# A graph layer with a fused 30-step FFN: extra work of a trip laid over other steps

## The diff under test

It moves work between the steps of a trip, and joins one instruction to another:

- The comparison of the one-hots becomes `g_mark`, in steps 0 and 8; the product `g_hot` stays in 1 and 9. The second tile's scalars go from step 8 to 5. In a step the tail and x pieces now come ahead of the one-hots.
- B's tail goes from steps 3, 4, 4, 5 (transpose, copy, multiply, read) to 4, 5, 6, 7; A's tail stays.
- The second tile of x goes from steps 6, 7, 7, 8 (transpose, copy, multiply, sum) to 8, 9, 9, 10. Its statistics go from 9 to 12, its norm from 11 to 14; the first tile's statistics from 3 to 4 and its norm from 5 to 6.
- The variance of a row tile of x is written in a fifth column of the `ve` of the quad whose power POOL takes next, and one power over five columns replaces `rs` and `x_rs`.
- `f_var` stands ahead of `f_sum` (`f_end`) and not behind it. It waits for the statistics that DVE has just issued.

```diff
@@ -88,8 +88,9 @@
...
 MUL_LAG = 2
-SCALARS_AT, HOT_AT = (0, 8), (1, 9)
-A_TAIL, B_TAIL = 10, 2
+SCALARS_AT, MARK_AT, HOT_AT = (0, 5), (0, 8), (1, 9)
+A_SUMMED, B_SUMMED = 10, 2
+A_TAIL, B_TAIL = (11, 12, 12, 13), (4, 5, 6, 7)
 assert B_FIRST + len(G_B) == SLOTS
@@ -149,7 +150,8 @@
...
 PROBES = 2 * (SIDES - 1)
-X_AT = (0, 6)
+X_AT = ((0, 1, 1, 2), (8, 9, 9, 10))
+X_STATS_AT, X_NORM_AT = (4, 12), (6, 14)
 BY_ACT = {True: (0, 1, 2), False: (0, 1)}
@@ -340,8 +340,8 @@
...
-        ve = [sb(f"ve{q}", [128, QT]) for q in range(QUADS)]
-        rs = [sb(f"rs{q}", [128, QT]) for q in range(QUADS)]
+        ve = [sb(f"ve{q}", [128, QT + 1]) for q in range(QUADS)]
+        rs = [sb(f"rs{q}", [128, QT + 1]) for q in range(QUADS)]
@@ -627,16 +627,15 @@
...
 
-            def x_rstd(i):
-                rstd(x_rs[0:R], x_ve[0:R], 1, "x_variance", i + 1, "x_rstd")
-
-
-            def f_rstd(n, q):
+            def f_rstd(n, q, x=None):
                 tiles = unit_tiles(n)
...
                     pool.wait_ge(S("stats"), n + 1)
-                    pool.tensor_scalar(ve[q][0:R], st[q][0:R, :, 2], 1.0 / D, EPS, ALU.mult, ALU.add).then_inc(S("variance"), 1)
-                rstd(rs[q][0:R, 0:tiles], ve[q][0:R, 0:tiles], tiles, "variance", n + 1, "rstd")
+                    pool.tensor_scalar(ve[q][0:R, 0:QT], st[q][0:R, :, 2], 1.0 / D, EPS, ALU.mult, ALU.add).then_inc(S("variance"), 1)
+                if x is not None:
+                    pool.wait_ge(S("x_variance"), x + 1)
+                wide = tiles + (x is not None)
+                rstd(rs[q][0:R, 0:wide], ve[q][0:R, 0:wide], wide, "variance", n + 1, "rstd")
 
@@ -674,13 +673,10 @@
...
-                    for e in range(2):
-                        if xx and s == X_AT[e] + 4:
-                            x_rstd(t * 2 + e)
...
-                        f_rstd(n + 3, (s + 3) % QUADS)
+                        f_rstd(n + 3, (s + 3) % QUADS, t * 2 + X_STATS_AT.index(s - 1) if xx and s - 1 in X_STATS_AT else None)
@@ -864,13 +860,13 @@
...
-                    if xx and s == X_AT[0] + 1:
+                    if xx and s == X_AT[0][1]:
...
-                    if xx and s == B_TAIL + 2:
+                    if xx and s == B_TAIL[1]:
...
-                    if xx and s == X_AT[1] + 1:
+                    if xx and s == X_AT[1][1]:
...
-                    if g and s == A_TAIL + 2:
+                    if g and s == A_TAIL[1]:
@@ -1077,7 +1073,7 @@
...
 
-            def g_hot(j):
+            def g_mark(j):
 
@@ -1085,6 +1081,10 @@
...
                                 ALU.is_equal).then_inc(S("hot_marked"), 1)
+
+            def g_hot(j):
+
+                e = j % 2
                 dve.wait_ge(S("hot_marked"), j + 1)
@@ -1173,13 +1173,15 @@
...
 
-            def x_var(i):
+            def x_var(i, n, q):
                 dve.wait_ge(S("x_mean"), i + 1)
-                v.tensor_scalar(x_ve[0:R], x_mv[0:R, 1:2], EPS, None, ALU.add).then_inc(S("x_variance"), 1)
-
-            def x_norm(i, at):
-                dve.wait_ge(S("x_rstd"), i + 1)
-                v.tensor_scalar(h_next[0:R, bass.ds(at, 1), :].rearrange("p t f -> p (t f)"), x_1[0:R], x_mv[0:R, 0:1], x_rs[0:R, 0:1],
+                at = unit_tiles(n)
+                v.tensor_scalar(ve[q][0:R, at:at + 1], x_mv[0:R, 1:2], EPS, None, ALU.add).then_inc(S("x_variance"), 1)
+
+            def x_norm(i, at, n, q):
+                dve.wait_ge(S("rstd"), n + 1)
+                by = unit_tiles(n)
+                v.tensor_scalar(h_next[0:R, bass.ds(at, 1), :].rearrange("p t f -> p (t f)"), x_1[0:R], x_mv[0:R, 0:1], rs[q][0:R, by:by + 1],
                                 ALU.subtract, ALU.mult).then_inc(S("x_normed"), 1)
@@ -1302,34 +1305,34 @@
...
                         f_low(n + 1, 1 - b)
-                    if g:
-                        for e in range(2):
-                            if s == SCALARS_AT[e]:
-                                g_scalars(t * 2 + (EARLY_G + e))
-                            if s == HOT_AT[e]:
-                                g_hot(t * 2 + (EARLY_G + e))
-                    if xx and s == B_TAIL:
+                    if xx and s == B_SUMMED:
                         g_copy(t * 2 + (EARLY_G - 1))
-                    if g and s == A_TAIL:
+                    if g and s == A_SUMMED:
                         g_copy(t * 2 + EARLY_G)
-                    if xx and s == B_TAIL + 3:
+                    if xx and s == B_TAIL[3]:
                         g_read(t * 2 + (EARLY_G - 1), xb_use(t, 1), g_x[0:R], g_out[1][0:R])
-                    if g and s == A_TAIL + 3:
+                    if g and s == A_TAIL[3]:
                         g_read(t * 2 + EARLY_G, xb_use(t, 3), g_x[0:R], g_out[0][0:R])
-                    if xx:
-                        for e in range(2):
-                            if s == X_AT[e] + 2:
-                                x_sum(t * 2 + e, e, xb_use(t, 2 * e))
-                            if s == X_AT[e] + 3:
-                                x_stats(t * 2 + e)
-                                x_mean(t * 2 + e)
-                                x_var(t * 2 + e)
-                            if s == X_AT[e] + 5:
-                                x_norm(t * 2 + e, u * 2 + e)
+                    for e in range(2):
+                        if xx and s == X_AT[e][3]:
+                            x_sum(t * 2 + e, e, xb_use(t, 2 * e))
+                        if xx and s == X_STATS_AT[e]:
+                            x_stats(t * 2 + e)
+                            x_mean(t * 2 + e)
+                            x_var(t * 2 + e, n + 4, (s + 4) % QUADS)
+                        if xx and s == X_NORM_AT[e]:
+                            x_norm(t * 2 + e, u * 2 + e, n + 2, (s + 2) % QUADS)
+                        if g and s == SCALARS_AT[e]:
+                            g_scalars(t * 2 + (EARLY_G + e))
+                        if g and s == MARK_AT[e]:
+                            g_mark(t * 2 + (EARLY_G + e))
+                        if g and s == HOT_AT[e]:
+                            g_hot(t * 2 + (EARLY_G + e))
                     if not (last and s + 3 >= SLOTS):
...
                         f_stats(n + 4, (s + 4) % QUADS)
+                        f_var(n + 4, (s + 4) % QUADS)
                     if end and s + QUADS >= SLOTS:
@@ -1337,8 +1340,6 @@
...
                         f_sum(n + QUADS, q, product(b, unit_tiles(n)))
-                    if not (last and s + 4 >= SLOTS):
-                        f_var(n + 4, (s + 4) % QUADS)
 
@@ -1554,24 +1555,24 @@
...
-                        if s == X_AT[0] + 1:
+                        if s == X_AT[0][2]:
...
-                        if s == B_TAIL + 2:
+                        if s == B_TAIL[2]:
...
-                        if s == X_AT[1] + 1:
+                        if s == X_AT[1][2]:
...
-                        if s == X_AT[0]:
+                        if s == X_AT[0][0]:
...
-                        if s == B_TAIL + 1:
+                        if s == B_TAIL[0]:
...
-                        if s == X_AT[1]:
+                        if s == X_AT[1][0]:
...
-                        if s == A_TAIL + 2:
+                        if s == A_TAIL[2]:
...
-                        if s == A_TAIL + 1:
+                        if s == A_TAIL[0]:
```

More of the change, by code:

```diff
@@ L321, in build @@
         x_mv = sb("x_mv", [128, 2])
-        x_ve = sb("x_ve", [128, 1])
-        x_rs = sb("x_rs", [128, 1])
         first = ExitStack()
@@ L1261, in _ @@
                         g_scalars(j)
+                        g_mark(j)
                         g_hot(j)
```

## What the kernel has to compute

```python
xn = layernorm(x)
agg = relu(segment_sum((xn @ Wg)[src] * w[:, None], dst, 12500))
x = x + agg + mix(xn)        # linear attention: (q @ (k^T v) / N) @ wo^T + bo, k and v layer-normed
h = layernorm(x)
for _ in range(30):
    h = h + 0.01 * tanh(h)
    h = h * sigmoid(h)
    h = layernorm(h) * ln_w + ln_b
    h = h @ W^T + b
x = x + h
```

## The kernel as it stood

| | us |
|---|---|
| median of three runs | 4040.45 |
| the profiled execution | 4040.07 |
| its span, first to last instruction | 4038.3 |
| PE, DVE, ACT, POOL busy | 3638.4, 3491.0, 3356.6, 3100.7 |
| PE, DVE, ACT, POOL busy, share of the span | 90%, 86%, 83%, 77% |
| mean silu (ACT L764) of 1024 columns | 1.03 |
| rounds 0 to 4 | 702.8, 729.2, 729.2, 722.0, 586.6 |

### Profiler output for the unedited kernel

How to read it: one execution, slowest core, us unless ns; L and a number is a source line. 1 busy time by engine, 2 the same in 40 slices (tenths; PEclk the granted TensorE clock), 3 DMA queues, 4 the chain that set the end, 5 groups by cost and what they waited for, 6 DMA issues and landing times.

```text
span 4038.3 us, 82503 instructions
## 1 busy us (share of the span) xinstructions
PE 3638.4 (90%) x30416; PEld 3235.8 (80%) x30416; DVE 3491.0 (86%) x6074; ACT 3356.6 (83%) x4895; POOL 3100.7 (77%) x3591
## 2 busy tenths in 40 slices
PE   0788868999899999999999999989999999999999
PEld 0565557888788888888888888888888888999999
DVE  6777668888888889888988888888988888999998
ACT  3333268888888899999898999989999999999998
POOL 5677788888888888888888888888888885555555
PEclk9999889999999999999999999999999999999999
DMA  8555332222223222232322222233222221100000
GB/s 292 170 160 151 112 89 80 81 80 81 82 79 101 84 83 79 80 86 76 108 84 81 79 84 84 78 91 96 77 82 85 78 83 47 53 1 1 1 1 27
DMA packets 215581, 340.29 MB, mean 84 GB/s; under 512 B 79352, under 2 KB 152694, under 8 KB 215186
## 3 DMA queue, kind: packets, MB, share of 16 engines
q0 software_dynamic: 80960, 219.99, 19.0%
q1 hardware_dynamic: 120126, 83.28, 7.1%
q10 hardware_dynamic: 14100, 31.75, 2.3%
HBM read 298.20 MB, written 36.65 MB: 83 GB/s over the span
## 4 chain that ended last, share of the span: by engine, by line
PE 36%; DVE 21%; POOL 20%; ACT 14%; issue 7%; DMA 1%; ACTq 0%; DVEq 0%; SPq 0%; POOLq 0%
PE MM L1475 17%; POOL gat_even L611 10%; PE TR L1467 10%; DVE st L1188 6%; ACT T L769 5%; POOL rs L579 5%; DVE v_low L1230 5%; ACT v_high L778 4%; PE AGG L1381 4%; ACT T L764 4%; DVE T L1213 3%; POOL T L646 2%; PE XB L1395 2%; POOL gat_odd L611 2%; PE MM L1427 2%
## 5 line engine op out<-in xcount | busy, mean ns | idle before, releaser
L611 POOL DMA_INDIRECT gat_even<-xn_d,src_cur x1496 | 1502.4, 1004 | 397.6 <-issue 387.3
L1475 PE MATMUL MM<-w_high,v_high 128*128 128x256 f32 x5880 | 1725.4, 293 | 0.0
L1475 PE MATMUL MM<-w_low,v_high 128*128 128x256 f32 x5880 | 1661.0, 282 | 0.0
L1475 PE MATMUL MM<-w_high,v_low 128*128 128x256 f32 x5880 | 1659.7, 282 | 0.0
L1188 DVE BATCH_NORM_STATS2 st<-T 128x6 f32<-128x512 f32 x1470 | 970.8, 701 | 181.4 <-ACT T L764 172.1
L1475 PEld LDWEIGHTS MM<-w_high,v_high 128*128 128x128 f32 x5880 | 1126.9, 192 | 0.0
L1475 PEld LDWEIGHTS MM<-w_low,v_high 128*128 128x128 f32 x5880 | 1125.6, 191 | 0.0
L1475 PEld LDWEIGHTS MM<-w_high,v_low 128*128 128x128 f32 x5880 | 1123.6, 191 | 0.0
L769 ACT ACTIVATE T<-T,sh,rs 128x256 f32<-128x256 f32 x2072 | 1095.3, 593 | 19.9 <-DVE sh L1198 19.9
L1467 PE MATMUL TR<-ident,T 128*128 128x128 f32 x5916 | 814.1, 281 | 207.8 <-DVE v_low L1230 154.2
L1467 PEld LDWEIGHTS TR<-ident,T 128*128 128x128 f32 x5916 | 649.3, 142 | 401.2 <-DVE v_low L1230 254.5
(11 more groups left out here) (201 smaller groups left out, 2454.1 us busy)
## 6 DMA issues: line engine op xcount, KB each, us to landing
gat_even<-xn_d,src_cur POOLq DMA_INDIRECT x1496
a_x<-in_x SPq DMA_DIRECT2D x24, 512.0 KB, 6.7
xn_d<-a_x ACTq DMA_DIRECT2D x24, 512.0 KB, 4.3
out_rows<-x_cur SPq DMA_DIRECT2D x23, 512.0 KB
a_x<-xn_d ACTq DMA_DIRECT2D x20, 512.0 KB, 3.7
x_n<-xn_d SPq DMA_DIRECT2D x80, 128.0 KB
x_d<-x SPq DMA_DIRECT2D x80, 128.0 KB
x_cur<-x_d SPq DMA_DIRECT2D x20, 512.0 KB, 4.5
```

The lines of the kernel that those rows point to most:

```text
L611: pool.indirect_dma_start(gat[gathered_in(j)][c][:], None, xn_d, bass.IndirectOffsetOnAxis(ap=src_cur[j % 2][:, c:c + 1], axis=0)).then_in ...
L1475: last = mm(MM[b][0:R, t // 2, t % 2 * D:(t % 2 + 1) * D], rows_, w, start=k == 0, stop=k == len(products) - 1)
```

## A guess before measuring

It took a ring of waits with loads peaking in different steps as the bound, POOL and PE as floors. Gains of 65.2 us (29 trips) and 22.6 us (round 0) made -88 us from 4040.1: 3952 us, range 3900 to 4012 us.

## Measured

The kernel now needs 2.8% less time.

The kernel after takes 3928.67 us (median of four, 3926.59 to 3931.38) against 4040.55 us: a ratio of 0.9723 with a 95% interval of 0.9706 to 0.9740, 112 us less. 3952 us were forecast. The execution that was profiled took 3931.38 us, with a span of 3929.6 us.

The account below looks back on a forecast made before the run.

Parts of the forecast that it names:

- the sign to look for: If right, steps 9 and 1 of a trip in rounds 1 to 3 take near 5.4 us on DVE.
- the low clock: PE, starved by late `v_low`, drops to 1.2 GHz; its end is worth 0.9 us a trip, inside the sum.
- the leeway: DVE's slack against POOL's pace in a two-gather step: 0.4 us before, 1.4 us with `ve` ahead of `f_sum`; main gain.
- The size of the wait: `ve` waits on DVE for the statistics just issued: 0.13 us a step, bounds nothing and 0.2 us.
- Joint power: POOL drops two `x_rs` of 0.59 us a trip, pays 0.15 us per added column: gains 0.87 us a trip.
- the half of POOL's waits that was left standing: Of POOL's 79.4 us of waits in the 29 gathering trips, half (39.7 us) was assumed to remain.
- its 680.2 us: Round 0, forecast to fall from 702.8 to 680.2 us, a gain of 22.6 us.
- PE's floor: PE's own work in rounds 1 to 3, put at 68.2 us a trip, with POOL late next at 69.2 us.
- (a): Rival: every step stays as long as its longest engine; 1.1 us a trip, 43 us gained, 3997 us; chance 0.16.
- (b): Rival: one-hot pieces in four steps hold POOL's `rs` or norm more often, 1.5 us more a trip; 4010 us; chance 0.08.
- (c): Rival: slower, the wait ahead of the sum lengthens each step by 0.13 us; put at 4070 us; chance 0.05.
- The tanh that waits for `x_norm`: In a round's last trip ACT's first fifth-quad tanh waits for step 14's `x_norm`: between 0 and 1 us, four times.

Follow-up runs that it names:

- the kernels one edit away: Kernel after with x statistics in steps 3 and 11, norm in 5 and 13: 3964.47 us; kernel after with variance behind the sum again: 3998.45 us.

## Looking back

### Why the prediction was right

**What bounds it.** Right: PE did not set the trips of the kernel before, which took 71.6 us with a third of PE's products gone.

**The one-hots.** The peak of step 9 went, and further than said: 6.22 to 4.63 us, where 5.4 was the sign to look for. The clock went with it. The prediction put the low clock at 0.9 us a trip (15 of 27 trips, 1.6 us each). The trace has it in 14 of the 27 ordinary trips and in one last trip, at 1.4 us each (73.2 against 71.8 us), 0.7 us a trip. It also counted it inside the leeway, where, by the averages above, it is all that the split gains alone in rounds 1 to 3. The split is worth 20 us alone and 22 us in the kernel after.

**Variance ahead of the sum.** The size of the wait was right, 0.12 us for 0.13 us. That the part was the main gain holds only in company: 39 us alone, 70 us as the last part taken away. For the leeway speak that DVE's waits for POOL vanished when it alone was made, and that in the kernel after the steps in which POOL has three gathers, some 5.4 us of its work, take 4.6 to 5.2 us on DVE. But the prediction had this one mechanism, and the traces show two more: which POOL instruction the one-hots meet (48 us of POOL's own work when the variance goes back) and, on the kernel before, how often the clock falls.

**Joint power.** A column costs 0.15 to 0.17 us (1.20 us for five), as taken; the part gives 8 us, since POOL was not alone at the floor.

**The sum.** POOL's own work in the 29 trips was put at 2006.6 us and is 2019.3 - 16.1 = 2003.2 us. That this is so close is luck. The powers fell by 38 us and not by 25, largely because the held `rs` of step 1 is gone; the norms fell by 14 us and the issue gaps by 5; and the gathers, counted as unchanged, rose by 28 us (990.1 to 1018.0), because the one-hots now meet them. The term that was mis-sized is the half of POOL's waits that was left standing: 39.7 us were allowed and 16.1 us are there. With the 3.4 us of own work that makes 27.0 us. Against it, round 0 came out 3.8 us longer than its 680.2 us and the trip without gathers 1.6 us longer. The 21.6 us that are left are what parts the profiled execution (3931 us) from 3952 within 1 us; the median lies 3 us lower. PE's floor was put at 68.2 us a trip and is (2019.3 - 23.3)/29 = 68.8 us, so PE and POOL (69.1 us) bind together.

**The rivals.** (a) fell: the trip is 3 us shorter, where steps as long as their longest engine would have given 1.1 us. (b) did not come about in this kernel, where POOL is held about as much as before: `rs` and norm less, the gathers more. That one-hots meet gathers at no cost, as the prediction took from step 9 before, is not so here: the first gather of step 9 takes 1.65 us in place of 1.05. The holding is real in the kernels one edit away, which lose 36 and 70 us and show it in their rows. In rounds 1 to 3 of the kernel before, `rs` and norm met the one-hots in step 1 (`rs` was held in 28 of 29 trips, as in the earlier trace rows, the norm ahead of it in 15), and in round 0 `rs` did in step 9 of every trip. (c) fell: DVE's wait for the statistics costs 0.12 us where ACT's pace covers it. The tanh that waits for `x_norm` in a round's last trip cost 0.4 us of ACT's wait each time; the last trips with gathers take 74.4 us, 5 us more than the others, and took 76 to 77 us, 4 us more, before.

### What to carry to other kernels

Where engines wait for each other in a ring, add up each engine's own work per period (span less waits) and compare: the largest is what rebalancing can reach as long as that work stays what it is, here 69.1 us on POOL against trips of 69.6. But it does not stay what it is. With the same instructions in another order POOL's own work in the 29 trips was 1982 us (one-hots in one step), 2003 us (the kernel after) and 2051 us (variance last), because its instructions take longer beside certain ones of DVE. First issue what another engine waits for, then the long work that nobody waits for, even at the price of a stall on its own engine (0.12 us a step here). A change of a step's order shifts which instructions meet; look at the durations of the other engine's instructions, not only at its waits, and try each shift instead of arguing it. And where the clock falls in some trips only, set the trips that kept it beside each other before a gain is put down to anything else.

### What the runs showed of the hardware

- A one-hot product with two SBUF inputs lengthens POOL's gathers too, not only its arithmetic: 1.65 us for 1.05 us (kernel after, step 9). The product itself may be the one that is longer: 1.17 us for 0.95 us, where a POOL instruction started 0.32 us behind it.
- A one-hot instruction with one SBUF input holds POOL as well: 1.35 us for 1.04 us of `rs`, beside an instruction of 0.55 us.
- POOL's power costs 0.59 us for one column, 0.72 us for two (round 0), 1.04 us for four and 1.20 us for five.
- A PE pause of 2.3 us in step 10 was followed by a stretch at 1.2 GHz in 15 of the 29 gathering trips of the kernel before, one of 1.94 us in seven of nine ordinary trips of round 0 after. In the 29 gathering trips of rounds 1 to 3 of the kernel after, no pause was longer than 1.6 us and no such stretch follows one. The length of the pause does not decide alone: 2.5 us in the kernel before with the early variance was followed by such a stretch in four of 29 trips.
